# Half of the images mixed inside the gather loop instead of ahead of the sort

**Profiler page.** One profiled execution on the slowest core, in us unless ns is written; L12 is line 12 of the kernel. 1 busy time (PEld: TensorE's weight loads), 2 busy tenths in 40 slices (PEclk: granted clock), 3 DMA queues, 4 the chain that ended last, 5 costly groups with the idle time before them and its releaser, 6 DMA issues. The chain is left out here.

```text
span 8100.6 us, 53397 instructions
## 1 busy us (share of the span) xinstructions
PE 3225.1 (40%) x14261; PEld 2007.9 (25%) x14323; DVE 3553.2 (44%) x6983; ACT 1993.6 (25%) x3992; POOL 4932.5 (61%) x4847
## 2 busy tenths in 40 slices
PE   7888698998002121212222222212121212221169
PEld 5566575666001010101000010101010101010157
DVE  6888699899532122222222221212122222245367
ACT  6888454554001111111111010111011111111022
POOL 4555200000577777777777777777777777777672
...
DMA packets 344330, 533.28 MB, mean 66 GB/s; under 512 B 159387, under 2 KB 235978, under 8 KB 319146
## 3 DMA queue, kind: packets, MB, share of 16 engines
...
## 5 line engine op out<-in xcount | busy, mean ns | idle before, releaser
L1153 POOL DMA_INDIRECT e_got<-rows,e_index x4352 | 4185.0, 962 | 1326.2 <-issue 1326.2
L1606 PE MATMUL ex_y_ps<-ex_hh,w_w 128*128 128x512 f32 x1024 | 630.6, 748 | 3791.0 <-ACT ex_hh L1624 3784.3
L1224 DVE TENSOR_TENSOR e_adv<-e_got,e_near 128x256 f32<-128x256 f32 x68 | 53.6, 789 | 3037.6 <-DMA e_got<-rows,e_index 2962.7
L1606 PEld LDWEIGHTS ex_y_ps<-ex_hh,w_w 128*128 128x128 f32 x1024 | 237.4, 242 | 4146.1 <-ACT ex_hh L1624 3837.3
L1168 ACT ACTIVATE e_index<-p_both 128x64 int32 (+1 forms) x68 | 17.3, 256 | 3888.0 <-DMA e_got<-rows,e_index 3888.0
L1588 PE MATMUL ex_hid_ps<-ex_tn,w_w 128*128 128x512 f32 x1024 | 597.4, 714 | 225.0 <-DMA ex_tn<-norm 225.0
L506 PEld LDWEIGHTS o_y_ps<-w_w,o_hh 128*128 128x128 f32 x4096 | 536.6, 192 | 257.9 <-issue 236.6
...
L506 PE MATMUL o_y_ps<-w_w,o_hh 128*128 128x128 f32 x4096 | 541.5, 275 | 16.8 <-ACT o_hh L526 16.8
L492 PE MATMUL o_hid_ps<-o_tn,w_w 128*128 128x512 f32 x1024 | 525.9, 596 | 3.3 <-DMA o_tn<-norm 3.3
L1641 DVE SCALAR_TENSOR_TENSOR ex_z<-ex_y_ps,w_b,ex_gate 128x512 f32<-128x512 f32 x192 | 144.2, 751 | 714.8 <-PE ex_y_ps L1606 714.8
L526 ACT ACTIVATE o_hh<-o_hid_ps,w_b 128x512 f32<-128x512 f32 x512 | 350.9, 687 | 420.3 <-PE o_hid_ps L492 420.3
...
## 6 DMA issues: line engine op xcount, KB each, us to landing
e_got<-rows,e_index POOLq DMA_INDIRECT x4352, 2.4
...
```

Of the source, the lines that this page charges most:

```text
L1153: pool.indirect_dma_start(got[:, at % 2, c, :], None, rows_d, bass.IndirectOffsetOnAxis(ap=index[:, at % 2, c:c+1], axis=0)).then_inc(S["g ...
L1606: last = pe.matmul(self.y_ps[:, :], self.weights.w2[:, e, f, :], self.hh[:, e % 2 * HID + f, :], start=(f == 0), stop=(f == HID - 1))
```

**Starting point.**

| | us |
|---|---|
| median of three runs | 8103.55 |
| the profiled execution's own time | 8102.29 |
| its span, first to last instruction | 8100.6 |
| mixer | 0 to 924.6 |
| sort and decoding | 924.6 to 2096.1 |
| gather loop (first gather to the end of the last) | 2096.1 to 7607 |
| finish | 7607 to 8100.6 |

**Reference program.**

```python
x = x + conv_block(layernorm_channels(x))            # "mid" in the kernel
t = tokens(x)                                        # 65536 x 128
n = layernorm(t)                                     # "norm"
h = (n @ W_gat).reshape(M, 4, 4)
src, dst = edges + self loops                        # 524288 edges
e = leaky_relu(a_src[src] + a_dst[dst])
alpha = softmax of e over the edges with one dst
agg = segment_sum(h[src] * alpha, dst)
scores = layernorm(agg).reshape(M, 4, 4).mean(1)
top two of scores -> gate g over 4 experts
out = t + sum over e of g[e] * (gelu(n @ W1[e] + b1[e]) @ W2[e] + b2[e])
```

**Modification.** The mixer is cut into a class of constants and a function that is called for some of the images. Ahead of the sort it is called for images 0 to 31. Images 32 to 63 are mixed by `Upper` in turns 0 to 33 of the gather loop, one image a turn; the steps of one image are spread over three turns (`image(at, 0)`, `image(at, 1)`, `image(at, 2)`). Gates of four images each are formed in turns 5, 9, ... 33, and turns 34 to 65 hold two expert tiles each. The loop's steps are laid out as `PLAN` says: 0 to 5 written out, 6 to 29 in a hardware loop of four, 30 to 37 written out, 38 to 61 in a loop, 62 to 68 written out. An upper token's `h` no longer goes through `rows`; it is added into `agg` by DVE, times `alone`, which is 1 unless `flag` is set. The upper half of `rows` is filled with zeros from a cleared `agg`. `flag` now looks at sources as well as destinations. POOL's add and shift of the mixer (`out1`, `xs`, `xm`) are DVE passes in the loop's version. SBUF and PSUM space is shared between the mixing and the expert tiles (`shared`, `banks`); `gt` of the finish lies in space that is spent by then. The upper part's semaphores grow from 21 to 58, the mixer's from 55 to 57.

```diff
+def staged(eng, plan, body):
+    for first, last, unroll in plan:
...
-def mixer(nc, io, tables):
+def mixer(nc, io, tables, constants, first, images, prepare):
...
-    FIRST, TAIL_ROUNDS = 8, 7
+    FIRST, TAIL_ROUNDS = 8, 11
...
+                if prepare and at == 4:
+                    sp.wait_ge(S["cleared"], 1)
+                    for q in range(2):
+                        sp.dma_start(tables["idle"][:, q, :], agg[:, HIS:HIS+HIS*ROW//32, :].rearrange("p b d -> p (b d)")).then_inc(S["zeros"], 16)
...
+                pool.memset(agg[:, HIS:2*HIS, :], 0.0).then_inc(S["cleared"], 1)
+                pool.wait_ge(S["cleared"], 1)
...
-                    act.activation(agg[:, bass.ds((k - 5) * BLK, BLK), :], ln2_ps[:, 0:BLK*ROW].rearrange("p (b r) -> p b r", r=ROW)[:, :, 0:16], ACT.Identity)
                     act.activation(rw[:, q, :, :], ln2_ps[:, 0:BLK*ROW].rearrange("p (b r) -> p b r", r=ROW), ACT.Identity).then_inc(S["rw"], 1)
...
-                go(v.tensor_reduce(top[:, :], dst[:, :], AX.X, ALU.max)); settle()
+                go(v.tensor_reduce(top[:, 0:1], dst[:, :], AX.X, ALU.max))
+                go(v.tensor_reduce(top[:, 1:2], src[:, :], AX.X, ALU.max)); settle()
+                go(v.tensor_tensor(top[:, 0:1], top[:, 0:1], top[:, 1:2], ALU.max)); settle()
...
-        LAST, TAIL_TURNS = CHUNKS + 1, 7
+        PLAN = ((0, 6, 1), (6, 30, 4), (30, 38, 1), (38, 62, 4), (62, CHUNKS + 1, 1))
...
-                    if x and isinstance(k, int) and k < x.WEIGHINGS:
-                        x.weigh_vector(v, k)
...
-    WEIGHINGS, FIRST = 4, 4
+    IMAGES, GROUP, SECOND = 32, 4, 34
+    WEIGHINGS = IMAGES // GROUP
...
+        self.S = ctx.enter_context(semaphores(nc, "ex", "flag open border gated gtp gtc gst ld0 ld1 hid gel y stt add fin go st0 st1 "
+            "x0 x1 t1 s1 b1 d1 rc1 r1 n1 u1 g1 i1 c1 z1 e1 o1 h2 c2 z2 e2 o2 xm t3 s3 b3 d3 rc3 r3 n3 u3 tn rw ag sx sn hold " + Gates.NAMES))
...
+    def weighs(self, at):
+        return 5 <= at < 5 + self.GROUP * self.WEIGHINGS and (at - 5) % self.GROUP == 0
+    def expert_turn(self, at):
+        return self.SECOND <= at < self.SECOND + TOKEN_TILES // 2
...
+    def sync(self, sp, k, at, turn):
+        if self.image(at, 1):
+            need(sp, S["xm"], k)
+            sp.dma_start(self.mid_d[k + (self.IMAGES - 1), :, :], self.m_xm).then_inc(S["sx"], 16)
+            if at + 1 < self.IMAGES:
+                u = (at + 1) % 2
+                sp.dma_start(self.m_x[:, u, :], self.x_d[k + (self.IMAGES + 1), :, :]).then_inc(S["x%d" % u], 16)
+        if self.image(at, 2):
+            need(sp, S["tn"], k - 1)
+            sp.dma_start(self.norm_d[k + (self.IMAGES - 2), :, :], self.m_tn).then_inc(S["sn"], 16)
+        if self.weighs(at):
+            sp.wait_ge(S["gtc"], g + 1)
+            sp.dma_start(part, self.rows[:, :]).then_inc(S["gst"], 16)
...
+    def vector(self, v, k, at, turn):
+        if self.image(at, 0):
+            self.moments(v, self.ln1, self.st1, self.mv1, "t1", "s1", "b1", "d1", "r1", k)
+        if self.image(at, 1):
+            need(v, S["c1"], k)
+            need(v, S["i1"], k)
+            v.scalar_tensor_tensor(out=self.m_z, in0=self.conv, scalar=n.scale[:, 0:1], in1=self.m_xn, op0=ALU.mult, op1=ALU.add).then_inc(S["z1"], 1)
+        if self.image(at, 2):
+            self.moments(v, self.ln2, self.st3, self.mv3, "t3", "s3", "b3", "d3", "r3", k - 2)
...
+        if self.weighs(at):
+            self.gates.vector(v, g, self.agg[:, bass.ds(g * width, width), :], self.ordered[:, :])
+        if self.expert_turn(at):
+            for j in range(2):
+                self.tile_vector(v, k, at, j)
...
-        mixer(nc, io, dict(xmid=mid, norm=norm, rows=rows.rearrange("(b j p) r -> b p j r", j=H*W//P, p=P), agg=agg[:, :, :], ROW=ROW))
+        mixer(nc, io, tables, constants, 0, IMAGES // 2, True)
...
         with nc.If(high):
+            mixer(nc, io, tables, constants, IMAGES // 2, IMAGES // 2, False)
```

581 lines of the change are left out of this document (382 added, 199 removed).

**Estimate beforehand.** The prediction took POOL's count of gathers to bound the loop. From 8102.3 us: -422.4 mixer rounds, -5.4 ACT copy, +4.6 sort, +2.8 semaphores, all else 0, giving 7681.9, forecast 7682; range 7660 to 7745.

**Outcome.** Change in run time: -5.2%.

The changed kernel takes 7675.74 us (median of four runs, 7674.26 to 7677.34), where the kernel before takes 8101.23 (8098.89 to 8103.63). The ratio is 0.9475, with a 95% interval of 0.9458 to 0.9491. The forecast was 7682, with a range of 7660 to 7745. The profiled execution took 7677.34 us, its span is 7675.6.

The account below looks back on a forecast made before the run.

Parts of the forecast that it names:

- What bounds the loop: Gather loop: its length is POOL's count of 4352 indirect gathers, 1.27 us each, 64 a turn.
- The mixer, removed part: Mixer ahead of the sort: 32 rounds of 13.2 us fall out, -422.4 us, bounds 403 to 432.
- The lost copy: Mixer: each remaining round loses one ACT copy into agg, 32 x 0.17 = -5.4 us, none to -9.
- The zeros: Mixer: POOL clears half of agg and SP writes it out twice, 3 MB; taken as 0, bounds 0 to +9.
- The sort: Start of the sort: DVE also takes the maximum of the second edge list, uncovered, +4.6 us.
- The moved part: Gather loop: mixing, gates and doubled expert tiles fit beside POOL's 80 us turns, 0; bound +24 us for gates.
- signs of being wrong: Gather loop: turns 2 to 33 longer than 80.2 us, or idle time before gathers naming ACT or DVE, not issue.
- Does the mixing slow POOL?: Gather loop: DVE's mixing, with PSUM operands, does not lengthen POOL's gathers, 0; at the shifts' price +230 us.
- the rival: Gather loop: DVE's mixing holds POOL up as the int16 shifts do, +230, 7912 us; chance 0.06, whole or part.
- the wider one: Gather loop: DVE passes with two SBUF inputs do hold POOL up; the gates' passes cost a few us.
- Rival (2): Gather loop: the turn's chain outlasts POOL's 80 us, so POOL waits for its buffers; 8110 us or more, chance 0.03.
- Semaphores: End of the upper part and mixer: 39 more semaphores to clear, 0.07 us each, +2.8 us (0 to +5).

Follow-up runs that it names:

- the run of lengths: Changed kernel plus some 14 us a turn of unused DVE tensor_tensor or tensor_scalar instructions, one length per turn; turns grew by -0.1 to 7.1 us over 80.03.

**Why the prediction was right, step by step.**

**What bounds the loop** was right: POOL's count of gathers. 400 us of work on each of three engines went in, and a plain mixing turn takes 80.00 us as before.

**The mixer, removed part**: 32 rounds at 13.2 us, -422.4, as forecast. **The lost copy** was under-sized, -5.4 forecast, -10.4 measured in the 29 rounds between the first sum and the 30th (and 0.9 more ahead of the first). I took the 0.17 us by which the next copy started later. The run with the copy put back shows that its whole 0.28 us counts, in rounds of either length: 8.1 us over 29 rounds, 9 over 32. The upper bound I gave, 9, was the right row read the right way, and should have been the value. The other 2 us are within the 3.8 by which these 29 rounds differ from run to run. **The zeros** were free, as taken: the tail of the stage is as long as before, to 0.3 us.

**The sort**: +4.6 for the second maximum, measured 4.5 between the arrival of the lists and the first pass on them (4.57 before, 503.85 to 512.94 now). The stage as a whole grew by 6.0. Runs of the same sort differ by 3.7 us among themselves, so the other 1.5 may be no more than that. The first crossing's wait was to be near 39 and is 37.1.

**The moved part**: 0 forecast, -0.9 measured. The chain behind attention was put at 28 us and is 24; a gate turn's extra work at 18 and DVE's idle time fell by 15.7 (41.7 to 26.1). The idle time before the next chunk was forecast at 35 us in mixing turns, and is 41.7, and at 33 in expert turns, where it is 30.5 to 36. Nothing in the sum hangs on that error. The gates lengthen their turns by 0.3 to 0.7 us, 5 in all. The gates of the kernel before cost as much in its first turns: from the first gather to the attention on the fourth chunk it took 336.7 us with them and takes 331.8 now. So the term is 0 as the prediction had it, a few us in either kernel. In other runs of the same loop a gate turn took up to 81.6 us. One of the prediction's own signs of being wrong did come true: turns 2 to 33 were not to be longer than 80.2 us, and the eight gate turns were (80.3 to 80.7). The sign was drawn tighter than the few us for the gates that the same text allows; the plain turns kept it.

**Does the mixing slow POOL?** The 0 was right, and so was the reason, the kind of operand. What was wrong is the price I gave the rival, 0.59 us for each us of DVE: the run of lengths shows that no such price exists. With the same 14 us it is 0 or 7, by the length of one instruction. And of the two readings of the Trainium skill's rule that I weighed, the wider one (two-input passes cost) is the one that holds. I had put the gates' two-input passes at a few us: 5. That the long gathers beside int16 tensor_tensor contradict the inferred remark on descriptor generation, as the prediction says, was read too quickly: the gather that took 2.92 us ended 0.8 behind the tensor_tensor that held it (7189.79 and 7190.60), so most of it ran beside the next one.

**The room.** Rival (2), a chain too long, was bounded by the fully serial 50 us. The two runs with more DVE work show that even 33 us more in each turn, gate turns included, make POOL wait for nothing, and that 46 us more cost it 57 us over 27 turns. The slack of one turn is not used up by one long turn, as the prediction had said for the gates.

**Semaphores**: +2.8 forecast. Between the last instruction of the loop's stage and the first of the next one, before and after:

```profile
7624.01 0.18 DVE L1258 COPY e_zlast<-e_out 128x24 f32<-128x24 f32 x1
7630.81 0.20 POOL L1292 MEMSET e_g_ident<- 128x128 f32 x1 [23.77 <-SPq L1288]
```

```profile
7195.53 0.18 DVE L1298 COPY e_zlast<-e_out 128x24 f32<-128x24 f32 x1
7204.40 0.20 POOL L1332 MEMSET e_g_ident<- 128x128 f32 x1 [25.71 <-SPq L1328]
```

6.80 and 8.87 us: 2.07 for 37 clears, 0.056 each, if the clears are all of it, where I had at most 0.07. The finish behind that took 1.4 us more, 471.2; in the ten other runs, where it is the same code, it took 469.6 to 471.3, and 469.8 before, so this is no more than runs differ.

In sum: -5.9 from the copy and the start beyond the forecast, +1.4 in the sort, -0.9 in the loop, +0.6 in the finish, and some tenths in the tail. They make -4.6, which is inside the range.
